# A graph attention network on eight cores: the number of keep-warm products of TensorE from the first paced group on

### What does this kernel compute?

```python
mask = adjacency_matrix.astype(jnp.float32) + jnp.eye(n) > 0
x = node_features
for l in range(3):
    si = x @ attn_w[l, :d]
    sj = x @ attn_w[l, d:]
    scores = si[:, :, None] + sj[:, None, :] + attn_b[l]
    scores = jnp.where(scores >= 0, scores, 0.2 * scores)
    scores = jnp.where(mask, scores, -jnp.inf)
    attn = jax.nn.softmax(scores, axis=-1)
    agg = jnp.einsum('bij,bjd->bid', attn, x)
    h = layernorm(x + agg, g1[l], beta1[l])
    ff = gelu(h @ W1[l] + b1[l]) @ W2[l] + b2[l]     # 256 -> 1024 -> 256
    x = layernorm(h + ff, g2[l], beta2[l])
return layernorm(node_features + x)
```

### Which lines change?

Every `keep_clock` from the first that waits for the work on gets half its number, rounded down. The 16 products ahead of them (8, 2, 4 and 2) stay, and so do all waits. Of the other 41 products 18 are left.

```diff
@@ -610,29 +610,29 @@
             spread(0)
             keep_clock(4)
             keep_clock(2)
-            keep_clock(2, smax_ready, 1)
-            keep_clock(2, adj_compared, 2)
-            keep_clock(4, nmax_ready, 1)
-            keep_clock(6, leaky_tiles, 2)
+            keep_clock(1, smax_ready, 1)
+            keep_clock(1, adj_compared, 2)
+            keep_clock(2, nmax_ready, 1)
+            keep_clock(3, leaky_tiles, 2)
             turn_columns()
-            keep_clock(2)
-            keep_clock(2, e_ready, 1)
+            keep_clock(1)
+            keep_clock(1, e_ready, 1)
             turn_p(0, 0)
             spread_gains()
-            keep_clock(3)
+            keep_clock(1)
             spread(1)
             turn_p(0, 1)
             spread_shifts()
             first_aggregate(0)
             first_aggregate(1)
-            keep_clock(3)
-            keep_clock(5, leaky_tiles, 4)
-            keep_clock(4, mv_ready[0], 2)
-            keep_clock(3, y_centred, 1)
+            keep_clock(1)
+            keep_clock(2, leaky_tiles, 4)
+            keep_clock(2, mv_ready[0], 2)
+            keep_clock(1, y_centred, 1)
             turn_n(0, 0)
             turn_n(0, 1)
             turn_p(1, 0)
-            keep_clock(5)
+            keep_clock(2)
             hidden(0, 0)
             turn_p(1, 1)
             hidden(0, 1)
```

### What does the profiler show before the change?

How to read it: one execution, slowest core, us unless ns; L and a number is a source line. 1 busy time by engine, 2 the same in 40 slices (tenths; PEclk the granted TensorE clock), 3 DMA queues, 4 the chain that set the end, 5 groups by cost and what they waited for, 6 DMA issues and landing times.

```text
span 181.6 us, 4431 instructions; the slowest of 8 cores (180.4 to 181.6 us)
## 1 busy us (share of the span) xinstructions
PE 170.8 (94%) x1489; PEld 147.6 (81%) x1489; DVE 149.6 (82%) x500; ACT 146.7 (81%) x338; POOL 102.8 (57%) x107
## 2 busy tenths in 40 slices
PE   5999997999999999999999999999999999999950
PEld 2675786989898889979988899989989899898840
DVE  0778999977879988986877997789759979899983
ACT  3298998999979998999898899999898959255600
POOL 4007281695691587097377775838963983905131
PEclk9999999999999999999999999999999999999996
DMA  5689999997000000000000000000000000002011
GB/s 164 199 254 282 271 281 123 137 251 279 32 2 0 4 4 0 4 0 2 4 0 0 4 2 0 4 2 0 4 0 0 4 2 0 4 13 105 4 58 58
DMA packets 8288, 11.57 MB, mean 64 GB/s; under 512 B 544, under 2 KB 5962, under 8 KB 8266
## 3 DMA queue, kind: packets, MB, share of 16 engines
q1 hardware_dynamic: 8208, 11.28, 23.5%
q10 hardware_dynamic: 58, 0.02, 0.1%
HBM read 10.25 MB, written 1.05 MB: 62 GB/s over the span
## 4 chain that ended last, share of the span: by engine, by line
PE 82%; DVE 9%; issue 3%; DMA 2%; ACT 1%; POOL 1%; POOLq 0%; DVEq 0%; ACTq 0%
PE f_bank L531 35%; PE f_bank L562 30%; PE agg_bank L483 8%; PE pt_bank L455 3%; PE nt_bank L508 3%; DMA attn_rows<-in_L_gnn_attn_w 2%; DVE junk L1212 1%; PE f_bank L386 1%; DVE s_masked L1225 1%; DVE g_lo L1310 1%; PE s_bank L441 1%; DVE bs L1247 1%; POOL norms L1706 1%; DVE bs L1354 1%; DVE mask L1189 1%
## 5 line engine op out<-in xcount | busy, mean ns | idle before, releaser
L1692 POOL TENSOR_TENSOR norms<-ve,mhalf_c 128x2 f32<-128x2 f32 (+1 forms) x27 | 19.6, 725 | 26.1 <-DVE ve L1263 25.7
L918 ACT ACTIVATE g_full<-f_bank,consts 128x256 f32<-128x256 f32 x72 | 29.8, 480 | 1.9 <-PE f_bank L531 1.8
L531 PE MATMUL f_bank<-n_hi,w_hi 128*128 128x256 f16 x192 | 28.8, 273 | 0.0
L531 PE MATMUL f_bank<-n_hi,w_lo 128*128 128x256 f16 x192 | 28.8, 273 | 0.0
L531 PE MATMUL f_bank<-n_lo,w_hi 128*128 128x256 f16 x192 | 28.8, 273 | 0.0
L562 PE MATMUL f_bank<-w_hi,g_lo 128*128 128x256 f16 x184 | 28.0, 273 | 0.0
L562 PE MATMUL f_bank<-w_lo,g_full 128*128 128x256 bf16 x184 | 27.9, 273 | 0.0
L562 PE MATMUL f_bank<-w_hi,g_full 128*128 128x256 f16 x184 | 27.9, 272 | 0.0
L531 PEld LDWEIGHTS f_bank<-n_hi,w_hi 128*128 128x128 bf16 x192 | 18.7, 98 | 2.5 <-ACT n_hi L897 0.2
L1310 DVE TENSOR_TENSOR g_lo<-g_full 128x512 bf16<-128x512 f32 x26 | 20.4, 786 | 0.3 <-ACT g_full L918 0.3
L531 PEld LDWEIGHTS f_bank<-n_hi,w_lo 128*128 128x128 bf16 x192 | 18.8, 98 | 2.2
(11 more groups left out here) (128 smaller groups left out, 390.9 us busy)
## 6 DMA issues: line engine op xcount, KB each, us to landing
w_in<-in_L_gnn_W SPq DMA_DIRECT2D x4, 1024.0 KB, 16.5
w_in<-in_L_gnn_W SPq DMA_DIRECT2D x8, 256.0 KB, 7.4
x_in<-in_x SPq DMA_DIRECT2D x4, 256.0 KB, 7.0
adj_in<-in_adj SPq DMA_DIRECT2D x4, 256.0 KB, 7.0
out<-x_new SPq DMA_DIRECT2D x3, 256.0 KB, 2.1
attn_row<-in_L_gnn_attn_w SPq DMA_DIRECT2D x2, 256.0 KB, 13.7
g_row<-in_L_gnn_g SPq DMA_DIRECT2D x2, 256.0 KB, 13.9
shift_row<-in_L_gnn_b SPq DMA_DIRECT2D x1, 256.0 KB, 12.5
```

Of the source, the lines that this page charges most:

```text
L531: mm = pe.matmul(f1_bank[q % BANKS][:, i, :], a[:, l, k, c * P:(c + 1) * P], b[w % 2][:, k, :], start=(first and i == 0 and k == 0), stop= ...
L918: a = act.activation(out[:, i, :], f1_bank[q % BANKS][:, i, :], ACT.Gelu, bias=b1_col[:, l, c:c + 1])
L1692: pool.tensor_tensor(rs[i][b][:, at], ve[i][b][:, at], mhalf_c[:, at], ALU.pow)\
```

### How fast was the old version?

| | before |
|---|---|
| median of 3 runs | 182.65 us (182.54 to 182.88) |
| the profiled execution's own time | 183.32 us |
| its span, slowest core (5) | 181.6 us |
| spans of the eight cores | 180.4 to 181.6 us |
| mean granted TensorE clock of the cores | 0.992 to 0.996 |

### Faster or slower?

The edit cost 0.75% of the run time.

The changed kernel is slower: 184.46 us as the median of five runs, against 182.88 us in the five runs of the kernel before; the ratio is 1.0075, with a 95% interval of 1.0049 to 1.0100. One of the five runs, at 211.16 us, had a whole die at a lower clock and is left out of the ratio; the other four took 183.74, 184.06, 184.46 and 185.13 us.

The account below looks back on a forecast made before the run. The prediction took a chain of small VectorE and ScalarE steps to bound the kernel's start, before dense matmuls from about 19.3 us. A direct gain of 0 to 0.2 us with the clock holding gave 182.7 us, likely 182.3 to 184.8.

Parts of the forecast that it names:

- likeliest case: Whole kernel: 182.7 us, no change; chance 0.48 for a time within 0.2% of the kernel before.
- the step that the clock would hold: After the rise near 8 us, TensorE keeps 2.4 GHz although filling falls from 18 products to 9, later 15 to 6.
- the direct gain: Before the dense matmuls at 19.30 us: 2.5 us of TensorE time go, hardly any on the path, gaining 0 to 0.2 us.
- The six unpaced products before the rise: Before about 8 us on the core read: these products stay, so its clock should rise to 2.4 GHz as before.
- The full level outlives an idle stretch: Kernel end, after the last matmul near 174.8 us: clock still 1.00 from 177 to 178 us, over 2 us idle.
- The strongest way to a slower kernel: First dense products, from 19.30 us: some 16 at 1.2 GHz, 0.11 us more each, cost 1.7 us; slower had chance 0.40.

### Why the prediction held in its range and missed in its likeliest case

The changed kernel took 184.46 us, with a ratio to the kernel before of 1.0075 (1.0049 to 1.0100). The prediction was 182.7 us, no change, with a range from 182.3 to 184.8 us and a chance of 0.40 for slower; the time lies in the range, but the likeliest case was not the one that came: the step that the clock would hold failed. **The main cause is that TensorE, fed with half of the filling between 7 and 11 us, stays at or falls back to 1.2 GHz until 13 to 15 us on some of the eight cores.** Halving those products alone gave 184.24 us, ratio 1.0067; halving only the later ones gave 183.25 us, ratio 1.0011.

- **Hardly any of the removed work lies on the path; the direct gain is 0 to 0.2 us.** Right. 2.5 us of TensorE time were taken away, and the quickest core's span is 180.4 us before and after, with the first dense product at 18.20 us in both.
- **The six unpaced products before the rise stay, so on this core the clock should rise as before.** Not so on every core. This was read from one core, whose clock rose at 8.0 us. The cores of before rise anywhere from 4.2 to 9.2 us in the profiled execution, and with only the later products halved two rose at 10.5 and 10.8 us. After the change two of eight missed that time and rose at 13.1 and 14.2 us. The metric is the slowest of eight, and a condition that one core meets says little about it.
- **The full level outlives an idle stretch of more than 2 us at the end of the kernel, the gaps that the change leaves are about that or shorter, so the level should hold.** This is the step that failed. The idle stretch at the kernel's end follows some 155 us of dense work (from 19.3 to 174.8 us). In the changed kernel the clock fell at 10.0 us on core 1 and at 18.3 us on cores 2 and 5, though TensorE had shown no idle stretch of even 1 us between the rise and either fall (core 1: 0.44 us at most; core 2: 0.81 us early on, and 0.59, 0.48, 0.23, 0.24 and 0.26 us last). Nor did such gaps by themselves bring the clock down: core 1 of the kernel before idled for 0.82 us at 6.2 us, after its rise, and kept its clock, with 14 products between 8 and 10 us where it now has 7. So it was the work that was too little; no long gap was needed. The Trainium skill, "TensorE: Matmul & The Clock Gate", section "A second HAM failure mode: psum-queue depth-cycling", says of a kernel that cycles through PSUM banks that frequent short idles between groups of matmuls make the clock swing between its two levels; the changed kernel's trace agrees with that, with the gaps just named. That work and not the number of instructions counts was shown by running the 18 paced products twice as wide: 183.48 us, ratio 1.0025, and no fall on any of the profiled cores.
- **The strongest way to a slower kernel: sparse filling isn't enough, or a core that rises later fails to rise, and the first dense products run at 1.2 GHz; 184.4 us.** This way came true in its first half, and the price was put on the wrong stretch; that its 184.4 us are nearly the measured time is luck. Slow dense products occur (the first 12 of them took 2.50 us on core 2, where they took 1.51 us on a core of the kernel before), and that core lost 0.7 us. The cores that rose late had the full clock again by then (four dense products took 0.61 us on core 4). The dear part lies ahead: at 1.2 GHz the transposes and the first aggregate from 10 to 15 us become the chain itself (four transposes take 1.06 us instead of 0.60), the first dense product starts at 19.80 instead of 18.20 us, and the core ends at 182.1 instead of 180.4 us.

Late rise and early fall were not separated by a run of their own: both appear when the products of 7 to 11 us are halved. The mean clocks of the cores tell them apart in part, as only a fall lowers them: in the changed kernel the slowest core had a fall in one of four executions, in the kernel with only the early products halved in four of six. Two things stay open: 0.48 us of the changed kernel's mean loss of 1.35 us that lie outside the cores' spans, and what keeps the twice-as-wide kernel 0.25% behind.

### What carries over to other kernels?

Filler products whose result nobody reads can be free on the critical path and still carry the time through the clock, so price them by what TensorE does without them, stretch by stretch, and not by their duration. Before thinning them, look at the rise of the clock on every core: with eight cores each comes to its level at another moment, and the slowest one counts. In this kernel the stretch around the first rise deserved filling most, since a small chain of transposes at half clock shifted all that followed, by 1.1 us and more; a fall in front of the dense work at 18 us cost 0.5 to 0.7 us, and the clock was back by 22 us.

### What did the runs show of the hardware?

- A single start of a program brings the eight cores to 2.4 GHz at different times: 4.2 to 9.2 us in the kernel before, with the same instructions on all of them.
- The granted clock fell from 1.00 to 0.50, 1.2 GHz, in the middle of sparse work: at 10.0 us on one core of the changed kernel, whose longest idle stretch since its rise at 6.6 us was 0.44 us. The kernel before, with the filling at full number, shows no fall inside the work on any of its profiled cores.
- The profile's clock column shows 1.00 ahead of the first rise, where products take 421 ns against 270 ns later. The duration of a known product tells the level there; the column does not.
- Products of zeros count for the clock: with half as many, three of eight profiled cores fell inside the work; with half as many but twice as wide, none did.
- Filling that runs at 1.2 GHz holds up the work behind it: twenty products before a small transpose started it at 10.09 us on a core that rose at 10.8 us, where a core at the full clock starts it at 9.27 us.
